# First mixture: value products ahead of hidden products, gates turned in their own bank, low parts on GpSimd, channels 128 to 191 turned twice by TensorE

## What was changed

`hidden` for the chunks 2 to 5 of the first image moves behind the last three `weighted`, and the gates' transposes come earlier, in bank 7 (`gate_bank`); the gate's exponential and weights move ahead of attention's last step; for the first image the biases and the output products of chunks 0 and 1 move ahead of the second image's gate logits and hidden products; the first image's three `hidden_low` go from DVE to POOL; ACT's list changes order; and layer norm writes the channels 128 to 191 once, with a second turned copy made by a matmul with the identity.

```diff
--- before.py
+++ after.py
@@ -39,8 +39,8 @@
 QK_TILES = 3
 STEPS = 3 * UNITS
 SCORE, KEYS, HEAD, QSIDE, KSIDE = 0, 2, 4, 6, 7
-PROJ_PLACES = ((6, 0), (6, C), (7, 0), (6, 0), (7, 0), (4, 0))
-LOGIT_BANKS = ((7, 7), (4, 7))
+PROJ_PLACES = ((6, 0), (6, C), (7, 0), (6, 0), (5, 0), (4, 0))
+LOGIT_BANKS = ((7, 6), (4, 7))
 Y_BANKS = ((4, 5), (6, 7))
 HD1 = C // (G1 * HG)
@@ -106,7 +106,7 @@
         outw_rows = sb("outw_rows", [B, 2, B, C])
-        yn = sb("yn", [128, NT, C + 64])
+        yn = sb("yn", [128, NT, C])
         ynt = yn[:, :, 0:D]
         h = sb("h", [128, NT, C])
         tT = sb("tT", [CH, 2, COLS])
@@ -302,9 +302,6 @@
             tiles = LN_TILES[tag]
             dve.wait_ge(s("ln_rstd"), LN_ORDER[tag] + 1)
             for t in tiles:
-                if tag in ("ln1_0", "ln1_1", "ln2_0", "ln2_1", "ffn1_0", "ffn1_1"):
-
-                    nc.vector.tensor_scalar(dst[:, t, C:], src[:, t, 128:C], mv[:, t, 0:1], rstd[:, t:t + 1], ALU.subtract, ALU.mult)
                 nc.vector.tensor_scalar(dst[:, t, 0:src.shape[-1]], src[:, t, :], mv[:, t, 0:1], rstd[:, t:t + 1],
                                         ALU.subtract, ALU.mult).then_inc(s("ln_norm"), 1)
@@ -352,7 +349,11 @@
                         .then_inc(s("turned_out"), 1)
         def turn_banks(tag, b):
-            return (0, 1) if tag in ("ret", "att1") else (HEAD, KSIDE) if b == 1 else (QSIDE, QSIDE)
+            return (0, 1) if tag in ("ret", "att1") else (HEAD, HEAD + 1) if b == 1 else (QSIDE, QSIDE)
+
+        def gate_bank(moe, b):
+
+            return KSIDE if (moe, b) == (0, 0) else Y_BANKS[b][1]
         def value_place(i):
@@ -405,8 +406,10 @@
             for n, i in enumerate(tiles):
                 pe.wait_ge(s("ln_norm"), LN_BASE[tag] + LN_TILES[tag].index(i) + 1)
                 r = ROWS[i % 3]
-                src = yn[0:r, i, 128:C + 64] if k else yn[0:r, i, 0:128]
-                last = nc.tensor.transpose(P[:, bank, n * 128:n * 128 + r], src, ident[0:r, 0:r])
+                spans = ((slice(0, 64), slice(128, C)), (slice(64, 128), slice(128, C))) if k else ((slice(0, 128), slice(0, 128)),)
+                for part, channels in spans:
+                    turned = nc.tensor.matmul if part.start else nc.tensor.transpose
+                    last = turned(P[part, bank, n * 128:n * 128 + r], yn[0:r, i, channels], ident[0:r, 0:r])
             last.then_inc(s("x_turned"), 1)
         def spectral(pool):
@@ -541,7 +544,7 @@
             part = slice(32 * b, 32 * b + EXPERTS)
             act.wait_ge(s("moe_cwT"), B * moe + b + 1)
-            nc.scalar.activation(cwT[part, 0:N], P[part, Y_BANKS[b][1], 0:N], ACT.Copy).then_inc(s("moe_cwT_out"), 1)
+            nc.scalar.activation(cwT[part, 0:N], P[part, gate_bank(moe, b), 0:N], ACT.Copy).then_inc(s("moe_cwT_out"), 1)
         def hidden_bias(act, moe, e, par):
@@ -690,18 +693,18 @@
             dve.wait_ge(s("moe_gelu"), (2 * e + b) * HC + 2 * q + 2 + moe * (2 * EXPERTS * HC))
             if isinstance(e, int) and e == 0:
                 dve.wait_ge(s("moe_cw_spread"), B * moe + b + 1)
-                weight = P[:, Y_BANKS[b][1], 0:NP]
+                weight = P[:, gate_bank(moe, b), 0:NP]
             else:
                 dve.wait_ge(s(f"cw_in{par}{b}"), 16 * ((e - par) // 2 + par + (3 + par) * moe))
                 weight = cwB[:, par, b, :]
             both = gelus[b][:, 2 * q:2 * q + 2, :]
             nc.vector.tensor_tensor(both, both, weight.unsqueeze(1).broadcast_to([128, 2, NP]), ALU.mult).then_inc(s("moe_scaled"), 1)
-        def hidden_low(dve, moe, e, b, q):
+        def hidden_low(engine, moe, e, b, q, own=nc.vector):
             part = slice(2 * q, 2 * q + 2)
-            dve.wait_ge(s("moe_hid_hi"), (2 * e + b) * (HC // 2) + q + 1 + moe * (EXPERTS * HC))
-            nc.vector.tensor_tensor(hid_lo[b][:, part, :], gelus[b][:, part, :], hid_hi[b][:, part, :].bitcast(F32), ALU.subtract)\
+            engine.wait_ge(s("moe_hid_hi"), (2 * e + b) * (HC // 2) + q + 1 + moe * (EXPERTS * HC))
+            own.tensor_tensor(hid_lo[b][:, part, :], gelus[b][:, part, :], hid_hi[b][:, part, :].bitcast(F32), ALU.subtract)\
                 .then_inc(s("moe_hid_lo"), 1)
         def moe_vector(dve, moe, early, before_last):
@@ -728,6 +731,9 @@
                         weights_lo(dve, moe, e + 1, 1 - par, (2,) if b else (0, 1))
             weights_lo(dve, moe, 1, 1)
+            if moe == 0:
+
+                dve.wait_ge(s("moe_hid_lo"), HC // 2)
             parts(0, 0, 1)
             early()
             expert(1, 1, False)
@@ -775,7 +781,7 @@
             pe.wait_ge(s("moe_cw"), B * moe + b + 1)
             for i in IMAGE[b]:
                 r = ROWS[i % 3]
-                last = nc.tensor.matmul(P[32 * b:32 * b + 32, Y_BANKS[b][1], (i % 3) * 128:(i % 3) * 128 + r], cw[0:r, i, :], ident[0:r, 0:r],
+                last = nc.tensor.matmul(P[32 * b:32 * b + 32, gate_bank(moe, b), (i % 3) * 128:(i % 3) * 128 + r], cw[0:r, i, :], ident[0:r, 0:r],
                                         start=True, stop=True, tile_position=None)
             last.then_inc(s("moe_cwT"), 1)
@@ -783,7 +789,7 @@
             part = slice(32 * b, 32 * b + EXPERTS)
             pe.wait_ge(s("moe_cwT_out"), B * moe + b + 1)
-            nc.tensor.matmul(P[:, Y_BANKS[b][1], 0:NP], b2s[part, 0, 2 * 128:3 * 128], cwT[part, :], start=True, stop=True)\
+            nc.tensor.matmul(P[:, gate_bank(moe, b), 0:NP], b2s[part, 0, 2 * 128:3 * 128], cwT[part, :], start=True, stop=True)\
                 .then_inc(s("moe_cw_spread"), 1)
         def moe_tensor(pe, moe):
@@ -809,7 +815,10 @@
             def biases(b):
                 part = slice(32 * b, 32 * b + EXPERTS)
-                pe.wait_ge(s("moe_scaled"), 3 * (b + 1) + moe * (EXPERTS * HC))
+                if (moe, b) == (0, 0):
+                    pe.wait_ge(s("att_proj_out"), NT)
+                else:
+                    pe.wait_ge(s("moe_scaled"), 3 * (b + 1) + moe * (EXPERTS * HC))
                 for k in range(2):
                     mm(P[:, Y_BANKS[b][k], 0:NP], b2s[part, moe, k * 128:(k + 1) * 128], cwT[part, :], start=True, stop=False)
@@ -831,14 +840,19 @@
             if moe == 0:
+                biases(0)
                 pe.wait_ge(s("moe_gelu"), 4)
                 xturn(pe, "ln2_1", IMAGE[1], 2)
+                outputs(0, 0, 0, (0, 1))
                 gate_logits(pe, moe, 1)
             pe.wait_ge(s("x_lo"), B * (X_TURN["ffn1" if moe else "ln2"] + 1))
             pe.wait_ge(s("x_hi"), 2 * B * (X_TURN["ffn1" if moe else "ln2"] + 1))
             hidden(pe, moe, 0, 0, 1)
-            biases(0)
-            outputs(0, 0, 0)
+            if moe == 1:
+                biases(0)
+                outputs(0, 0, 0)
+            else:
+                outputs(0, 0, 0, (2, 3, 4, 5))
             gate_turned(pe, moe, 1)
             hidden(pe, moe, 1, 1, 0, (0, 1))
             gate_spread(pe, moe, 1)
@@ -1020,8 +1034,12 @@
                 if n == 26:
                     prstd(pool, "ln2_0")
                 low_exponentials(n)
+            hidden_low(pool, 0, 0, 0, 0, nc.gpsimd)
             for tag in ("ln2_1", "att1_0", "att1_1", "ffn1_0", "ffn1_1"):
                 prstd(pool, tag)
+                if tag == "ln2_1":
+                    hidden_low(pool, 0, 0, 0, 1, nc.gpsimd)
+                    hidden_low(pool, 0, 0, 0, 2, nc.gpsimd)
                 if tag == "att1_1":
                     pool.wait_ge(s("moe_y"), B * EXPERTS)
@@ -1189,6 +1207,8 @@
             for n in range(STEPS):
                 if n == 1:
                     value_out(IMAGE[0])
+                if n == STEPS - 1:
+                    gate_exp(act, 0, 0)
                 exponentials(n)
                 high_exponentials(n)
                 if n % 3 == 2 and n >= 5:
@@ -1210,17 +1230,15 @@
                 if n in (29, 31, 33):
                     act.wait_ge(s("att_scoresT"), 3 * (UNITS - GROUP))
                     weights_hi(act, 0, 0, 0, ((29, 31, 33).index(n),))
-            gate_exp(act, 0, 0)
-            head_out(UNITS - 1)
-
             hidden_bias(act, 0, 0, 0)
             gelu(act, 0, 0, 0, 0, 0)
+            head_out(UNITS - 1)
             gelu(act, 0, 0, 0, 0, 1)
             gate_out(act, 0, 0)
+            gelu(act, 0, 0, 0, 0, 2)
             aevacuate(act, "proj", (1,))
-            gelu(act, 0, 0, 0, 0, 2)
+            hidden_high(act, 0, 0, 0, 0)
             gelu(act, 0, 0, 0, 0, 3)
-            hidden_high(act, 0, 0, 0, 0)
             gelu(act, 0, 0, 0, 0, 4)
             gelu(act, 0, 0, 0, 0, 5)
             hidden_high(act, 0, 0, 0, 1)
@@ -1510,6 +1528,8 @@
                     maxima(n + 4)
                 if n % 3 == 2 and -1 <= n < STEPS - 1:
                     fold((n + 1) // 3)
+                if n == STEPS - 1:
+                    gate_weights(dve, 0, 0, step, settle)
                 if n % 3 == 2 and n >= 5:
                     head_out(n // 3 - 1)
                 if n == -4:
@@ -1557,7 +1577,6 @@
```

(26 more changed lines are left out.)

## What the kernel has to compute

```python
a = softmax(einsum('bhnd,bhmd->bhnm', q, k) * scale)        # 12 heads of 16
x = x + (a @ v).reshape(b, n, d) @ proj_w.T + proj_b
t = layernorm(x, ln2_g, ln2_b).reshape(-1, d)
logits = t @ gate_w.T + gate_b
top_val, top_idx = top_k(logits, 2)
cw = zeros((T, 8)).at[arange(T)[:, None], top_idx].add(softmax(top_val))
for e in range(8):                                           # HIDDEN = 768
    he = gelu(t @ w1[e].T + b1[e], approximate=False)
    ye = he @ w2[e].T + b2[e]
    out = out + cw[:, e:e + 1] * ye
return x + out
```

## Where the time went without the edit

| | before |
|---|---|
| median of 3 runs | 690.27 us (686.49 to 695.29) |
| profiled execution's own time | 689.32 us |
| its span in the trace | 687.5 us |
| PE busy | 603.9 us, 88% |
| DVE busy | 442.3 us, 64% |
| ACT busy | 361.0 us, 53% |
| POOL busy | 215.1 us, 31% |
| mean granted clock of PE | 0.907 |

### Profiler output for the unedited kernel

The page is one execution under the profiler, slowest core; times in us unless marked ns, Lnnn a source line. Parts: engine busy times, 40 slices in busy tenths (PEclk is TensorE's granted clock), DMA queues, the critical chain, the costliest instruction groups (busy, mean ns, idle before and its releaser), DMA issues.

```text
span 687.5 us, 9785 instructions
## 1 busy us (share of the span) xinstructions
PE 603.9 (88%) x3420; PEld 533.6 (78%) x3420; DVE 442.3 (64%) x886; ACT 361.0 (53%) x660; POOL 215.1 (31%) x257
## 2 busy tenths in 40 slices
PE   5897887798779888799999999985599999999897
PEld 5766575467567778688999999953477899999886
DVE  0574744446666674547866667576745987779993
ACT  0253643132476766456777666444243677775740
POOL 3001001100357755100000000010016999899850
PEclk9998997598599996979999999997679999999996
DMA  8980000800318300005433322100000633330000
GB/s 288 332 285 0 1 1 0 302 21 2 103 45 165 111 1 0 22 1 164 128 102 98 92 84 67 32 0 1 0 2 21 191 101 101 100 100 11 0 1 31
DMA packets 38153, 53.43 MB, mean 78 GB/s; under 512 B 4194, under 2 KB 29676, under 8 KB 37968
## 3 DMA queue, kind: packets, MB, share of 16 engines
q1 hardware_dynamic: 36188, 51.45, 25.7%
q10 hardware_dynamic: 1892, 1.44, 0.8%
q0 software_dynamic: 32, 0.01, 0.0%
HBM read 50.27 MB, written 3.65 MB: 78 GB/s over the span
## 4 chain that ended last, share of the span: by engine, by line
PE 58%; DVE 21%; ACT 9%; issue 5%; POOL 3%; DMA 2%; SPq 1%; ACTq 1%; POOLq 0%; DVEq 0%
PE P L760 17%; PE P L805 16%; DVE gelus L698 2%; PE P L2010 2%; PE P L1818 2%; DMA patches<-in_patches 2%; PE P L1887 2%; PE P L1930 2%; DVE hid_lo L704 2%; PE P L769 1%; DVE yn L308 1%; ACT gelus L531 1%; DVE stats L292 1%; POOL pt_lo L1016 1%; PE P L2169 1%
## 5 line engine op out<-in xcount | busy, mean ns | idle before, releaser
L320 POOL TENSOR_TENSOR rstd<-varr,neghalf 128x3 f32<-128x3 f32 (+1 forms) x22 | 17.9, 812 | 375.9 <-DVE varr L298 375.8
L531 ACT ACTIVATE gelus<-P,b1now 128x334 f32<-128x334 f32 x192 | 99.9, 539 | 63.9 <-PE P L760 61.8
L805 PE MATMUL P<-hid_hi,w_parts 128*128 128x334 f32 x576 | 121.1, 319 | 0.0
L698 DVE TENSOR_TENSOR gelus<-gelus,cwB 128x668 f32<-128x668 f32 x84 | 78.1, 946 | 51.0 <-ACT gelus L531 50.8
L805 PEld LDWEIGHTS P<-hid_hi,w_parts 128*128 128x128 f32 x576 | 95.8, 191 | 2.4 <-issue 1.9
L805 PE MATMUL P<-hid_lo,w_parts 128*128 128x334 f32 x384 | 90.9, 318 | 0.0
L704 DVE TENSOR_TENSOR hid_lo<-gelus,hid_hi 128x668 fp32r<-128x668 f32 x96 | 85.8, 941 | 3.2 <-ACT hid_hi L538 3.1
L538 ACT ACTIVATE hid_hi<-gelus 128x668 fp32r<-128x668 f32 x96 | 68.8, 756 | 25.4 <-DVE gelus L698 25.0
L1016 POOL TENSOR_TENSOR pt_lo<-pt,pt_hi 128x668 fp32r<-128x668 f32 (+1 forms) x36 | 58.9, 1637 | 40.6 <-ACT pt_hi L1175 40.6
L760 PE MATMUL P<-x_hi,w1a_hi 128*128 128x334 f32 x192 | 63.9, 333 | 2.9 <-ACT gelus L531 2.4
L805 PEld LDWEIGHTS P<-hid_lo,w_parts 128*128 128x128 f32 x384 | 66.2, 191 | 0.0
(11 more groups left out here) (316 smaller groups left out, 1178.3 us busy)
## 6 DMA issues: line engine op xcount, KB each, us to landing
raw<-in_w SPq DMA_DIRECT2D x16, 576.0 KB, 5.9
raw<-in_w SPq DMA_DIRECT2D x16, 384.0 KB, 3.6
raw<-in_w SPq DMA_DIRECT2D x32, 192.0 KB, 5.0
cwB<-cw_rows SPq DMA_DIRECT2D x28, 167.0 KB, 3.1
k_group<-k_start SPq DMA_DIRECT2D x3, 1002.0 KB, 7.0
patches<-in_patches SPq DMA_DIRECT2D x2, 1280.0 KB, 11.9
vst<-v_start SPq DMA_DIRECT2D x1, 2304.0 KB, 8.5
wqkv<-in_qkv_w SPq DMA_DIRECT2D x1, 1536.0 KB, 13.9
```

The lines of the kernel that those rows point to most:

```text
L320: nc.gpsimd.tensor_tensor(rstd[:, t], varr[:, t], neghalf[:, t], ALU.pow).then_inc(s("ln_rstd"), 1)
L531: nc.scalar.activation(gelus[b][:, c, :], P[:, (6 * b + c) % 4, 0:NP], ACT.Gelu if moe == 0 else ACT.Gelu_apprx_tanh, bias=b1now[par][:, c ...
L698: nc.vector.tensor_tensor(both, both, weight.unsqueeze(1).broadcast_to([128, 2, NP]), ALU.mult).then_inc(s("moe_scaled"), 1)
L805: last = mm(dst, w, x_, start=False, stop=(done and n >= 3 and c == HC - 1))
```

## Measured

Faster: a run takes 0.61% less time than it did.

The changed kernel takes 685.97 us (median of 20 runs, 679.88 to 695.04); the kernel before takes 689.54 us (20 runs, 685.38 to 695.29). The ratio is 0.9939, with a 95% interval of 0.9912 to 0.9965: about 4.2 us faster (the two medians are 3.6 us apart). Ratios leave out the slow executions that every kernel has, and the medians do not, so the two can differ. The time lies inside the forecast range and 1.4 us above the forecast of 684.6 us, but the gain is smaller than forecast, and only part of it came about as forecast.

What follows compares the result with a forecast made beforehand. Where the change acts, PE's list was taken as bound by a chain over all engines, not its own work. Terms 3.0 + 1.8 + 0.7 + 0.2 = 5.7 us take 690.3 to 684.6 us, 8 times in 10 between 680.0 and 690.0.

Steps and rivals of the forecast that it cites:

- Work into idle time: First image's biases (1.39 us) and ten output products (about 1.6 us) go into PE's idle time: together 3.0 us.
- The clock: The slow stretch behind PE's half-idle one, at 0.66 clock, loses about 2.9 us; less idle time recovers 0.7 us.
- The chain 1.8 us shorter: Moved hidden chunks, earlier gate transposes and fewer layer norm copies start the second image's hidden products 1.8 us earlier.
- The other layer norms: Copies of channels that leave the layer norms outside the second image's chain bring little, 0.2 us.
- The way to the other side: POOL's two late subtractions delay DVE's layer norm, and ten output products run at low clock before the gate logits: 691.5 us.

## Review

### Why the prediction was right, and where it was wrong

The kernel went from 689.54 to 685.97 us, ratio 0.9939 (0.9912 to 0.9965), where 684.6 us was forecast: a gain of 4.2 us by the ratio, for 5.7 us as the sum of four terms. The main cause of the gain is the one forecast first: work that PE had to do anyway, the first image's biases and ten output products, was put into PE's idle time while the second image went through its layer norm. With this alone put back the kernel took 691.72 us, ratio 1.0027 (0.9983 to 1.007), and the gain was gone. It pays twice: 3.0 us of work leave the end of the stretch, and the products that follow run at full clock. What kept the gain small is a new wait, which the forecast did not have. With DVE's copy of the last heads but one alone put ahead of the gate weights again, the kernel took 680.75 us, ratio 0.9862 (0.9808 to 0.9917).

- **Work into idle time, 3.0 us forecast.** Right in mechanism and size: the output products left at the end of the stretch take 2.97 us less. The forecast counted ten output products as 1.6 us "by three in 0.62 us", which would give 2.1 us; but products overlap, five of them start within 0.76 us in the kernel before, and the ten took 1.65 us where they now stand. From the turn of the last heads to the transposes of the second image's gates, the kernel went from 29.96 to 24.80 us, and its idle time there from 5.2 to 1.7 us (length less PE's busy time).
- **The clock, 0.7 us forecast.** Mis-sized. In that stretch the granted clock went from 0.83 to 1.00. The twelve products of the gate logits alone went from 2.88 to 1.69 us, 1.2 us. The second image's hidden products took 6.16 us in place of 7.50 us, and this holds a new wait of 1.18 us for ACT's gelu. So the clock gave 2.5 us net. With the biases and the output products put back, the logits took 2.87 us again and the whole stretch 32.93 us, 8.1 us more, for 3 us of work. So idle time that work fills was worth its own length and the half clock that followed it. In the trace matmuls of 334 columns start every 0.28 us in the slow stretches and every 0.15 us in the others. The Trainium skill, "TensorE: Matmul & The Clock Gate", section "Part 1: The HAM clock gate", gives these two states of the clock gate as 1.2 and 2.4 GHz. The trace agrees: 334 columns in 0.28 us are 1.2 GHz.
- **The chain 1.8 us shorter.** This is the step that failed. It said that the last value products would come sooner, as two hidden chunks no longer stand ahead of them, and that the second image's hidden products would start 1.8 us earlier for the shorter chain. The last value products started at 279.11 us in place of 279.95 us, and the turn of the last heads at 281.02 in place of 281.11 us. I had followed PE's list and not DVE's: the gate weights moved ahead of the copy of the last heads but one, and the value products of the last heads wait for that copy. PE idled 3.74 us for it and then ran at half clock. With the copy first, the stretch from the turn of the fifth group of heads to that of the sixth took 10.36 us in place of 15.05 us. The second image's hidden products started 0.94 us earlier, not 1.8 us, and even that is the clock's: the gate logits ahead of them started 0.25 us later (294.88 against 294.63 us), held by the ten output products put ahead of them, and were 1.2 us shorter. Up to the operand of the logits the chain was 0.6 us shorter (293.97 against 294.58 us), and the output products took that back.
- **The other layer norms, 0.2 us forecast.** Wrong by far. Writing the channels once, alone, made the kernel before 5.5 us faster (684.16 us, ratio 0.992, 0.9885 to 0.9954). Between those two turns of heads PE had a granted clock of 0.65 and 0.66 in the two profiles of the kernel before, and 1.00 with the single copy alone: 15.53 us became 11.33 us. In the changed kernel this is eaten by the wait above, and putting the copies back cost only about 1.0 us (ratio 0.9953 against 0.9939), inside the noise. That the sum came out near the measured time is in part luck: the clock was counted too low, the chain too high, and two effects that the forecast did not have, the wait and the clock ahead of it, nearly cancel.
- **The way to the other side.** POOL's two late subtractions were to hold up the layer norm on DVE. They did not in the profiled execution: the first of them began at 291.12 us, near the end of the three applications, which took 0.96 us from 290.47 us. POOL seems to have held up DVE, but at the gate weights: an operation on three columns took 1.41 us and ended at 274.86 us, with POOL's subtraction for attention, which the kernel before has too, at 274.83 us. With the three low parts of the mixture back on DVE the ratio was 0.995 (0.9895 to 1.0005), 0.8 us slower than the changed kernel and inside the noise.

In the profiled execution the second attention, which the change hardly touches, took 87.98 us in place of 85.04 us, and this hides most of the gain in the span. This may be more than chance. It took 87.96 us again in the kernel with only the biases and output products put back, and 83.17 us in a second profile of the kernel before, 84.75 us with the copy of the heads put first, 84.67 us with the second copies of channels put back and 82.98 us with the single copy alone. Whether the changed kernel tends to a longer second attention, and why, is open: each of these is one execution. Why the single copy keeps the clock up is not settled either. In the group of heads before, at 248 to 267 us, PE is busy for 13.74 of 16.03 us with it and for 13.70 of 16.82 us without, so it idles 0.8 us less with the single copy. In the changed kernel, and with the copy of the heads put first or the output products put back, PE idles 2.3 us there too; the three profiles with the second copies have 3.1, 3.2 and 5.0 us, and half clock behind them. No run varied this idle time by itself.

### What to carry to other kernels

When an operation is moved earlier in the list of an engine, go through what stands behind it there: a small chain put ahead of one short copy cost some 5 us here. On PE, price idle time by what follows it as well: behind the wait of 3.74 us the same products kept PE busy 1.8 us longer (11.31 us against 9.54 us with the copy put first), and where 3.0 us of work filled idle time, what followed was 2.5 us shorter. And when a change has several parts, time each alone: here one part was worth as much as all of them together.

### What the runs showed of the hardware

- DVE operations on three columns, which take 0.16 us by themselves, took 0.98, 1.33, 1.41, 1.44 and 1.58 us while POOL subtracted, and each ended within 0.05 us of the end of a POOL operation. In the kernel before it is a TENSOR_SCALAR at 276.85 us, which ends at 278.18 us, with POOL ending at 278.15 us:

```profile
276.54 1.61 POOL L1016 TENSOR_TENSOR pt_lo<-pt,pt_hi 77x668 fp32r<-77x668 f32 x1 [1.52 <-ACT pt_hi L1175]
...
276.85 1.33 DVE L668 TENSOR_SCALAR s<-gtmp 128x3 f32<-128x3 f32 x1
...
278.43 0.16 DVE L672 TENSOR_TENSOR s<-s,gtmp 128x3 f32<-128x3 f32 x1
```

- A reciprocal and a copy out of PSUM on DVE that fell into POOL's operations were not held up (0.18 us at 273.24 us in the changed kernel, 0.51 us at 272.06 us with the copy of the heads put first). The Trainium skill, "GPSIMD Engine Reference", section "Key points", says that the two engines share their way to SBUF and that DVE's instructions with two SBUF inputs or in a 2-port mode contend. The multiplication of 1.41 us has two SBUF inputs and agrees. The delays here look less like a slower rate than like waiting for the other's instruction to end; no run separates the two.
- Less DVE work at one place went with another clock of PE later. In the kernel before, the layer norm at 251.7 us has three more operations of 0.31 us each than with the single copy, and the stretch from 265.58 us, some 14 us later, took 15.53 us in place of 11.33 us.
- Half clock came without one long wait ahead of it. In the 16.8 us before that slow stretch the longest single wait of PE was this one:

```profile
263.17 0.93 PE L1996 MATMUL P<-q_group,k_group 128*128 128x334 f32 x2 [0.98 <-ACT pt L1167]
```

In the changed kernel the longest single wait there was 1.00 us, and the clock stayed full until the wait of 3.74 us.
